# Second attention layer: row maxima moved into free rows of the queries, ones into free rows of the low keys

## Chip, cores and metric

The kernel runs on one NeuronCore of a Trainium2 chip. The metric is the device time of one execution in microseconds (us), lower is better. TensorE (PE) does the matmuls and has a separate row for its weight loads (PEld); VectorE (DVE), ScalarE (ACT) and GpSimd (POOL) do elementwise work; SyncE (SP), ACT and POOL issue DMA transfers.

## What is computed

Two attention layers over four samples of 1024 queries with 320 features and a context of 64 rows with 192 features. The first has 20 heads of 16, the second 8 heads of 40; the second uses 60 context rows as keys, and the last 4 rows for a second attention over channels, whose result is added. Cut to what matters for the change:

```python
# second layer, its main attention
query = hidden_states @ Wq
keyt, valt = enc @ Wk, enc @ Wv                # enc: 60 context rows
scores = einsum('bhqd,bhkd->bhqk', qh, kh) * d ** -0.5   # 8 heads, d = 40
hs = softmax(scores, axis=-1) @ vh
...
out = (hs + ca_hs2) @ Wout + b_out + residual
```

## The kernel before

Everything lies with features on partitions and queries along the free axis, in halves of 512 queries, so there are eight halves: two for each of four samples. Precision is kept by splitting numbers into a high and a low part (`H`, `L`): a product is high x high + high x low + low x high, three matmuls that add up in one PSUM bank.

**The scores of the second layer.** The 8 heads lie in three tiles `t` of queries `q1H`, `q1L`, with 3, 3 and 2 heads of 40 rows: 120, 120 and 80 of 128 rows are used. Keys are block matrices `KB1H` and `KB1L` (high and low), one slot of 64 columns per head and tile. A pair of heads `p` (0 to 3) fills one bank of 128 keys x 512 queries; pair 1 spans two tiles, so `COMBOS` lists five (tile, pair) products. `scores1` on PE does three matmuls for each, and one more for each pair: `ones1[:, p]` x `nmaxT1`. This adds minus the row maximum of each head to all its keys, so that the exponential on ACT stays in range.

**Where the maxima come from.** `maxima1` multiplies queries and high keys (queries on partitions), DVE reduces over keys to `nmax1` (128 x 8), `shift1` on PE transposes four of these into the bank `maxT` (8 x 512), and `shift1` on ACT copies it to `nmaxT1`. `scores1` on PE waits for that copy. Behind the four pairs, ACT takes exponentials (L803) and PE sums them (`sums1`, L1398), then DVE takes a reciprocal (L1051), and so on.

**What sets the order.** Each engine runs its own queue in order, and the same lists of steps, written out by hand, set it on all of them: `START`, then three turns of a loop over `STEADY` (its entries marked 1 belong to the next sample), then `LAST`. The second layer of one half runs between steps of the first layer (`project0`, `maxima0`, `attend0`, `output0`) of a later half, and between `channel_maxima`, pairs of matmuls for the channel attention that DVE reduces. Banks are handed out in rings in the order of the list: three banks for the first layer, four for the second. PE fills a bank only when the use before it has been read. `hold` steps are matmuls with no use but to keep PE busy.

The second layer's scores stand at four kinds of place:
- A: sample 0, half 0, in `START` (from 99 us of the profile)
- B: half 1 of samples 0, 1 and 2, in the loop (from 151, 303 and 456 us)
- C: half 0 of samples 1, 2 and 3, at the end of the loop (from 264, 417 and 567 us)
- D: sample 3, half 1, in `LAST` (from 604 us)

The DMA queues around them: at the start and at B, SP copies the first layer's queries into the stacked tile `QS` (L510), 64 KB each; in START ACT issues a third of these (`third_rows`, L721). POOL loads the next half's input, 768 KB (`load_x`, L599). The ones are loaded with the last group of constants and rounded by ACT (L690).

Of the kernel before, what the change touches and what calls it, by code (L numbers as in the profile page):

```python
# [173 lines left out]
def names_of(steps):  # L174

    for name in ring1_order(steps):
        if name[0] == "fin":
            yield from ((*name, t) for t in range(3))
        else:
# [60 lines left out]
        ("channel_maxima", 0), ("shift1", 1), ("channel_maxima", 1), ("scores1", 1, 0), ("channel_maxima", 2),  # L240
# [17 lines left out]
         ("second", ("W1", "ones1", "mKB1", "mCAS", "OH1", "E1", "bo1", "EX")))  # L258
# [5 lines left out]
def layers(nc, a, scr, out):  # L264

    with ExitStack() as ctx:
# [33 lines left out]
        ones1 = loaded("ones1_sb", "ones1", [P, PAIRS1, P])  # L300
# [9 lines left out]
        nmaxT1 = sb("nmaxT1", [P, HALF], F32R)  # L310
# [155 lines left out]
        def _(sp):  # L466
# [4 lines left out]
            def load_first(part):  # L471
                for group, names in LOADS_OF[part]:
                    for k in names:
# [4 lines left out]
                        if k in ("ones0", "ones1"):  # L478
                            sp.wait_ge(cleared, 2)
# [188 lines left out]
        def _(act):  # L668
# [984 lines left out]
```

## Time and profile before

| | |
|---|---|
| median of 3 runs | 673.63 us (670.0 to 678.27) |
| the profiled execution | 673.65 us |
| its span, first to last instruction | 672.0 us |
| mean granted clock of TensorE, share of full speed | 0.958 |
| busy: PE, PEld, DVE, ACT, POOL | 91%, 64%, 54%, 44%, 14% |
| instructions | 10795 |

Busy shares are means over stages with different limits. The timeline lists instructions in order of time, merged where alike; the chain of waits goes back from the last instruction to what released it at each step. "SPq" and "ACTq" are DMA issues, which do not count as busy. A DMA's landing is counted from the start of its issue.

### The profile page before, as it was taken

How to read it: one execution, taken by the hardware profiler on the slowest of the kernel's cores; microseconds unless marked ns; L12 is line 12 of the kernel's file. 1: busy time of each engine (PE TensorE's matmuls, PEld its weight loads, DVE VectorE, ACT ScalarE, POOL GpSimd, SP SyncE). 2: the span in 40 equal slices, each digit the busy share in tenths (PEclk: the TensorE clock that was granted, in tenths of full speed). 3: DMA queues.
4: the chain of work that ended last, by engine and by line, in shares of the span. 5: the costliest groups of instructions: out<-in, count | busy, mean ns of one | idle time of the engine just before them, and what ended most of it. 6: DMA issues, size and time to landing. Idle time of an engine off the chain costs nothing.

```text
span 672.0 us, 10795 instructions
## 1 busy us (share of the span) xinstructions
PE 612.4 (91%) x3763; PEld 429.9 (64%) x3763; DVE 360.5 (54%) x658; ACT 293.8 (44%) x587; POOL 97.2 (14%) x79
## 2 busy tenths in 40 slices
PE   6999979898999998998999998998999988989795
PEld 4766765675657765675657765676557765665474
DVE  4656461757673446457573545458673545457504
ACT  2334426433464453532464454443465464523261
POOL 5151600050040020050031010031031010000000
PEclk8899989999899979998899979999999999999898
DMA  8955460025101341015100341015200340000002
GB/s 257 280 138 207 113 159 2 8 49 143 46 3 36 89 125 60 19 38 144 48 1 24 95 131 60 1 45 145 58 1 21 99 131 13 1 12 1 0 2 78
DMA packets 35279, 48.43 MB, mean 72 GB/s; under 512 B 13139, under 2 KB 17667, under 8 KB 35232
## 3 DMA queue, kind: packets, MB, share of 16 engines
q1 hardware_dynamic: 33024, 41.72, 22.9%
q0 software_dynamic: 1248, 4.72, 2.3%
q10 hardware_dynamic: 960, 1.31, 0.8%
q8 instruction: 36, 0.59, 0.4%
q14 instruction: 11, 0.09, 0.0%
HBM read 17.85 MB, written 9.60 MB: 41 GB/s over the span
## 4 chain that ended last, share of the span: by engine, by line
PE 72%; DVE 11%; ACT 6%; issue 5%; DMA 3%; SPq 1%; POOL 1%; ACTq 0%; DVEq 0%; POOLq 0%
PE bank L1210 52%; PE bank L1435 7%; PE bank L1299 3%; DVE nmax L973 3%; PE bank L1143 2%; DMA QS<-nmaxT 1%; ACT recH L751 1%; PE bank L1253 1%; DMA X_sb<-in_xT 1%; DVE nmax L1045 1%; PE bank L1158 1%; DVE cmax L1077 1%; PE bank L1479 1%; ACT XH L708 1%; PE bank L1398 1%
## 5 line engine op out<-in xcount | busy, mean ns | idle before, releaser
L1077 DVE TENSOR_REDUCE cmax<-bank 128x1 f32<-128x512 f32 x96 | 60.6, 680 | 20.1 <-PE bank L1210 19.8
L832 ACT ACTIVATE PO<-bank 128x384 f32<-128x384 f32 x128 | 52.6, 507 | 25.6 <-PE bank L1210 25.3
L743 ACT ACTIVATE loaded_P<-bank 128x512 f32<-128x512 f32 x80 | 43.0, 599 | 44.7 <-PE bank L1210 44.3
L658 POOL TENSOR_TENSOR XL<-X_sb,XH 128x1024 fp32r<-128x1024 f32 x8 | 18.9, 2359 | 260.5 <-ACT XH L708 260.5
L973 DVE TENSOR_REDUCE nmax<-bank 128x8 f32<-128x512 f32 x64 | 40.8, 680 | 18.0 <-PE bank L1210 18.0
L1435 PE MATMUL bank<-PO,X1N_sb 128*64 128x192 f32 x512 | 48.5, 332 | 0.0
L1435 PEld LDWEIGHTS bank<-PO,X1N_sb 128*64 128x64 f32 x512 | 34.0, 136 | 11.5 <-issue 7.9
L1210 PE MATMUL bank<-GS_sb,CAS_sb 127*128 127x512 f32 x96 | 36.6, 448 | 3.3 <-DMA GS_sb<-q1H 2.3
L1210 PE MATMUL bank<-PO,V_sb 128*128 128x512 f32 x80 | 38.5, 630 | 0.0
L1037 DVE TENSOR_TENSOR q1L<-bank,q1H 128x512 fp32r<-128x512 f32 x24 | 16.6, 691 | 39.1 <-ACT q1H L784 39.1
L1210 PE MATMUL bank<-QS,KS_sb 116*128 116x512 f32 x80 | 29.9, 450 | 8.3 <-DMA QS<-nmaxT 4.3
L1025 DVE SCALAR_TENSOR_TENSOR X_sb<-bank,bo_sb,X_sb 128x512 f32<-128x512 f32 x24 | 18.0, 749 | 33.3 <-PE bank L1210 33.2
L715 ACT CAST q0H<-bank 128x512 fp32r<-128x512 f32 x24 | 14.1, 587 | 49.1 <-PE bank L1210 49.1
L803 ACT ACTIVATE PO<-bank 128x512 f32<-128x512 f32 x32 | 19.2, 599 | 32.4 <-PE bank L1210 32.3
L1210 PE MATMUL bank<-CAS_sb,GS_sb 128*128 128x384 f32 x128 | 31.6, 358 | 0.8 <-DMA CAS_sb<-cmaxT 0.3
L751 ACT ACTIVATE recH<-rec,group_rows 128x128 fp32r<-128x128 f32 x64 | 20.4, 391 | 25.2 <-DVE rec L1051 24.2
L1210 PE MATMUL bank<-KB0H_sb,q0H 128*128 128x512 f32 x64 | 25.3, 459 | 6.4 <-DVE nmax L973 5.9
L784 ACT CAST q1H<-bank 128x512 fp32r<-128x512 f32 x24 | 14.1, 591 | 37.5 <-PE bank L1210 37.5
L1210 PE MATMUL bank<-XH,Wq0H 128*128 128x512 f32 x72 | 26.5, 423 | 3.3 <-issue 3.3
L1210 PE MATMUL bank<-q0H,Wo0H 128*128 128x512 f32 x72 | 25.5, 409 | 3.0 <-ACT q0H L765 2.6
L1210 PEld LDWEIGHTS bank<-CAS_sb,GS_sb 128*128 128x128 f32 x128 | 22.3, 188 | 8.7 <-ACT PO L832 4.0
L1210 PEld LDWEIGHTS bank<-GS_sb,CAS_sb 127*128 127x128 f32 x96 | 18.4, 200 | 14.3 <-issue 4.7
(178 smaller groups left out, 1300.4 us busy)
## 6 DMA issues: line engine op xcount, KB each, us to landing
QS<-q0H SPq DMA_DIRECT2D x156, 64.0 KB, 2.0
X_sb<-in_xT POOLq DMA_DIRECT2D x6, 768.0 KB, 6.5
QS<-q0L SPq DMA_DIRECT2D x64, 64.0 KB, 2.0
out_T<-x1T SPq DMA_DIRECT2D x8, 512.0 KB, 3.3
X_sb<-in_xT SPq DMA_DIRECT2D x2, 768.0 KB, 8.9
QS<-q0H ACTq DMA_DIRECT2D x20, 64.0 KB, 6.4
QS<-nmaxT SPq DMA_DIRECT2D x8, 160.0 KB
scratch_V<-early_V SPq DMA_DIRECT2D x1, 1280.0 KB, 7.6
```

Source lines behind the costliest of these rows:

```text
L658: nc.gpsimd.tensor_tensor(XL[:], X[:, 0:2, half(s)], XH[:, 0:2].bitcast(F32), ALU.subtract)\
L743: R0.read(nc.scalar.activation(P0[:, i], R0.bank("sT", s, i)[:], ACT.Exp, scale=SCALE0), "sT", s, i)
L751: nc.scalar.activation(recH[:, c], rec[:], ACT.Copy, scale=group_rows[:, c:c + 1]).then_inc(rec_hi, 1)
L803: R1.read(nc.scalar.activation(P1[:, p], R1.bank("sT", s, p)[:], ACT.Exp, scale=SCALE1), "sT", s, p)
L832: R1.read(nc.scalar.activation(PCA[:, n % CSLOTS], R1.bank("csT", p, kt)[:, 0:PC], ACT.Exp, scale=SCALE1), "csT", p, kt)
L973: R0.read(nc.vector.tensor_reduce(nmax0[:, qt, 8 * t:8 * t + 8], R0.bank("max", s, qt, t)[:].rearrange("p (h k) -> p h k", k=NK), axis=AX. ...
L1025: R0.read(nc.vector.scalar_tensor_tensor(x, R0.bank("wo", s, t)[:], bo0[:, t:t + 1], x, ALU.add, ALU.add), "wo", s, t)
L1037: R1.read(nc.vector.tensor_tensor(q1L[:, t], R1.bank("q", s, t)[:], q1H[:, t].bitcast(F32), ALU.subtract), "q", s, t)
L1077: R1.read(nc.vector.tensor_reduce(cmax2[:, m, s:s + 1], R1.bank("cmax", m, s)[:], axis=AX.X, op=ALU.max), "cmax", m, s)
L1210: last = nc.tensor.matmul(ring.bank(*name)[0:rows, 0:cols], lhsT, rhs, start=(i == 0), stop=(i == len(parts) - 1))
L1299: last = nc.tensor.matmul(sums0[32 * c:32 * c + 32, 0:P], OH0[:, p], P0[:, p, P * c:P * c + P], start=(p == 0), stop=(p == PAIRS0 - 1))
L1435: last = nc.tensor.matmul(sums1[64 * i:64 * i + 64, 0:C], X1N[:, kt, head:head + 64], PCA[:, n % CSLOTS, C * i:C * i + C], start=(kt == 0) ...
```

## The change

The product of ones and maxima no longer has a matmul of its own. The 120 or 80 used rows of a tile leave 8 or 48 unused. For each tile, ACT now copies the maxima to a small `nmaxT1` (8 x 512), waits for its own copy, and issues three DMA transfers that put the 3, 3 and 2 rows of maxima into `q1H` behind the query rows (`MAX1`). Once, in START, ones are put into the same rows of `KB1L`. The product of low keys and high queries runs over all 128 rows and so adds the shift; the products with the high keys, and those of `maxima1`, take 120 or 80 rows, so that they do not touch the maxima. `scores1` on PE does the products of high keys first, then those of low keys, and in pair 0 waits for the three transfers between them; it no longer waits for the copy.

The ones take a new way in START: POOL clears rows 64 to 127 of the low keys' tile, SP loads the ones in three transfers behind the loads of the second layer's keys, and ACT rounds them (`set_ones1`) behind the first layer's third projection. POOL's low keys and PE's `weights_ready` wait for that. Two memsets on DVE, a load and a copy of the old tile go.

Five entries of the lists move: at A, `attend0` part 0 goes ahead of the scores; at B, `maxima0` part 0 and a `channel_maxima`; at C, one `output0`; at D, one `channel_maxima`.

```diff
 # lists of steps (START, STEADY twice, LAST), cut
-("maxima1", 0, 0, 3), ("hold", 0, 5), ("shift1", 0, 0), ("scores1", 0, 0, 0),
+("maxima1", 0, 0, 3), ("hold", 0, 5), ("shift1", 0, 0), ("attend0", 0, 1, 0), ("scores1", 0, 0, 0),
...
 # SP
+            def ones1():
+                sp.wait_ge(rows_clear, 1)
+                for t, (slots, pairs) in enumerate(((slice(0, 4), slice(0, 2)), (slice(4, 8), slice(1, 3)), (slice(8, 10), slice(3, 4)))):
+                    sp.dma_start(home["ones1"][MAX1[t], slots].rearrange("h s k -> h (s k)"),
+                                 a["ones1"][HEAD1[t]:HEAD1[t] + HEADS1[t], pairs].rearrange("h p k -> h (p k)")).then_inc(ones1_here, 16)
...
 # POOL, context_done
-                nc.gpsimd.memset(CAS[96:P].bitcast(F32), 0.0).then_inc(rows_clear, 1)
-                pool.wait_ge(rows_clear, 1)
+                for i, tile in enumerate((home["ones1"][64:P], CAS[96:P].bitcast(F32))):
+                    nc.gpsimd.memset(tile, 0.0).then_inc(rows_clear, 1)
+                    pool.wait_ge(rows_clear, i + 1)
 # POOL, keys1
+                    if isinstance(b, int) and i == 3:
+                        pool.wait_ge(ones1_set, 1)
...
 # ACT
+            def set_ones1():
+                act.wait_ge(ones1_here, 3 * 16)
+                nc.scalar.copy(KB1L[64:P], home["ones1"][64:P]).then_inc(ones1_set, 1)
...
             def shift1(b, s):
                 R1.wait_full(act, b, "maxT", s)
-                R1.read(nc.scalar.copy(nmaxT1[0:H1], R1.bank("maxT", s)[0:H1]), "maxT", s)
+                R1.read(nc.scalar.copy(nmaxT1[:], R1.bank("maxT", s)[0:H1]), "maxT", s)
+                R1.wait_read(act, b, "maxT", s)
+                for t in range(3):
+                    act.dma_start(q1H[MAX1[t], t].bitcast(F32), nmaxT1[HEAD1[t]:HEAD1[t] + HEADS1[t]].bitcast(F32))\
+                        .then_inc(shift1_here, 16)
...
 # PE
             def weights_ready():
...
-                pe.wait_ge(rows_clear, 1)
+                pe.wait_ge(rows_clear, 2)
+                pe.wait_ge(ones1_set, 1)
...
             def scores1(b, s, p):
                 if p == 0:
                     pe.wait_ge(blocks1_ready, b * 7 + 6)
-                    R1.wait_read(pe, b, "maxT", s)
-                parts = []
+                parts, behind = [], []
                 for i, (t, pair) in enumerate(COMBOS):
                     if pair == p:
+                        n = ROWS1[t]
                         kh = KB1H[:, 2 * i:2 * i + 2].rearrange("p h k -> p (h k)")
                         kl = KB1L[:, 2 * i:2 * i + 2].rearrange("p h k -> p (h k)")
-                        parts += [(kh, q1H[:, t]), (kh, q1L[:, t]), (kl, q1H[:, t])]
-                products(R1, b, ("sT", s, p), P, parts + [(ones1[:, p], nmaxT1[:])])
+                        parts += [(kh[0:n], q1H[0:n, t]), (kh[0:n], q1L[0:n, t])]
+                        behind.append((kl, q1H[:, t]))
+                products(R1, b, ("sT", s, p), P, parts + behind,
+                         lo=() if p else ((len(parts), shift1_here, (b * 2 + s) * 48 + 48),))
```

PE at place B, in the loop, before: from the transposes of the maxima (L1369) on; GS and CAS are the channel maxima. In these fences rows that only set registers, or that repeat the row ahead of them, are left out.

```order
L1369 MATMUL bank<-ident_sb,nmax 8x128 [waits l1_bank2_read,l1_bank3_read]
L1369 MATMUL bank<-ident_sb,nmax 8x128 x3
L1210 MATMUL bank<-GS_sb,CAS_sb 128x512 [waits l1_bank3_read,blocks1_ready,gs_here]
L1210 MATMUL bank<-GS_sb,CAS_sb 128x512 [waits l1_bank0_read]
L1210 MATMUL bank<-q1H,KB1H_sb 128x512 [waits l1_bank1_read,l1_bank2_read,blocks1_ready]
L1210 MATMUL bank<-q1L,KB1H_sb 128x512
L1210 MATMUL bank<-q1H,KB1L_sb 128x512
L1210 MATMUL bank<-nmaxT,ones_sb 128x512
```

PE at the same place after the change (line numbers shift by 19; KB0H is the first layer's `maxima0`):

```order
L1388 MATMUL bank<-ident_sb,nmax 8x128 [waits l1_bank2_read,l1_bank3_read]
L1229 MATMUL bank<-GS_sb,CAS_sb 128x512 [waits l1_bank3_read,blocks1_ready,gs_here]
L1229 MATMUL bank<-GS_sb,CAS_sb 128x512 [waits l1_bank0_read]
L1229 MATMUL bank<-KB0H_sb,q0H 128x512 [waits l0_bank0_read]
L1229 MATMUL bank<-KB0H_sb,q0H 128x512 [waits l0_bank1_read]
L1229 MATMUL bank<-GS_sb,CAS_sb 128x512 [waits l1_bank1_read,blocks1_ready,gs_here]
L1229 MATMUL bank<-GS_sb,CAS_sb 128x512 [waits l1_bank2_read]
L1229 MATMUL bank<-q1H,KB1H_sb 128x512 [waits l1_bank3_read,blocks1_ready]
L1229 MATMUL bank<-q1L,KB1H_sb 128x512
L1229 MATMUL bank<-q1H,KB1L_sb 128x512 [waits shift1_here]
```

The matmul of ones and maxima is gone, two of `maxima0` and two more channel maxima stand ahead of the scores, and the third product of the scores waits for the transfers (`shift1_here`), where the first had waited for the copy (`l1_bank2_read`).

ACT at place A, in START, before: the copy of the maxima (L796), then the exponentials of the second layer (L803, PO) and of the first (L743, loaded_P).

```order
L796 CAST nmaxT<-bank 8x512 [waits l1_bank3_full]
L803 ACTIVATE PO<-bank 128x512 [waits l1_bank0_full,l1_bank3_read]
L803 ACTIVATE PO<-bank 128x512 [waits l1_bank1_full]
L803 ACTIVATE PO<-bank 128x512 [waits l1_bank2_full]
L743 ACTIVATE loaded_P<-bank 128x512 [waits sums0_done,l0_bank2_full]
```

ACT at the same place after the change:

```order
L811 CAST nmaxT<-bank 8x512 [waits l1_bank3_full]
L814 DMA q1H<-nmaxT 3x512 [waits l1_bank3_read]
L814 DMA q1H<-nmaxT 3x512
L814 DMA q1H<-nmaxT 2x512
L758 ACTIVATE loaded_P<-bank 128x512 [waits sums0_done,l0_bank2_full]
L758 ACTIVATE loaded_P<-bank 128x512 [waits l0_bank0_full]
L758 ACTIVATE loaded_P<-bank 128x512 [waits l0_bank1_full]
L758 ACTIVATE loaded_P<-bank 128x512 [waits l0_bank2_full]
L822 ACTIVATE PO<-bank 128x512 [waits l1_bank0_full,l1_bank3_read]
```

Three DMA issues stand behind the copy, the first of them waiting for it, and the first layer's four exponentials now come before the second layer's.

PE at place A, before: from the transposes on; QS and KS are the first layer's scores.

```order
L1369 MATMUL bank<-ident_sb,nmax 8x128 [waits l1_bank3_read,l1_bank2_read]
L1210 MATMUL bank<-q1H,KB1H_sb 128x512 [waits l1_bank0_read,l1_bank3_read,blocks1_ready]
L1210 MATMUL bank<-q1L,KB1H_sb 128x512
L1210 MATMUL bank<-q1H,KB1L_sb 128x512
L1210 MATMUL bank<-nmaxT,ones_sb 128x512
L1210 MATMUL bank<-q1H,KB1H_sb 128x512 [waits l1_bank1_read]
```

PE at place A after the change:

```order
L1388 MATMUL bank<-ident_sb,nmax 8x128 [waits l1_bank3_read,l1_bank2_read]
L1229 MATMUL bank<-QS,KS_sb 128x512 [waits blocks0_ready,third_here,l0_bank2_read,stack_here,l0_bank1_read]
L1229 MATMUL bank<-QS,KS_sb 128x512 [waits l0_bank0_read,shift_here0]
L1229 MATMUL bank<-QS,KS_sb 128x512 [waits l0_bank1_read]
L1229 MATMUL bank<-QS,KS_sb 128x512 [waits l0_bank2_read,shift_here1]
L1229 MATMUL bank<-q1H,KB1H_sb 128x512 [waits l1_bank0_read,blocks1_ready]
L1229 MATMUL bank<-q1L,KB1H_sb 128x512
L1229 MATMUL bank<-q1H,KB1L_sb 128x512 [waits shift1_here]
L1229 MATMUL bank<-q1H,KB1H_sb 128x512 [waits l1_bank1_read]
```

The four scores of the first layer have moved ahead of the second layer's; the fourth of them waits for a bank (`l0_bank2_read`) that ACT frees by the exponential of the first.

## Rows read from the trace of the kernel before

**Rows 1.** The page: busy us (share) by engine; the chain's shares.

```profile
PE 612.4 (91%) x3763; PEld 429.9 (64%) x3763; DVE 360.5 (54%) x658; ACT 293.8 (44%) x587; POOL 97.2 (14%) x79
PE 72%; DVE 11%; ACT 6%; issue 5%; DMA 3%; SPq 1%; POOL 1%; ACTq 0%; DVEq 0%; POOLq 0%
```

**Rows 2.** Instructions on the maxima's tile: ns min/median/max, first and last start.

```profile
L1210 PE MATMUL bank<-nmaxT,ones_sb x32: 389/394/398, 100.6 to 610.6; 128*128 128x512 f32 x32
L796 ACT CAST nmaxT<-bank x8: 569/575/577, 99.1 to 603.9; 8x512 fp32r<-8x512 f32 x8
```

**Rows 3.** Timeline of START: start us, us, engine, line, [idle before].

```profile
78.89 0.63 PE L1210 MATMUL bank<-X1H,W1H 128*128 128x512 f32 x2
79.09 0.59 ACT L715 CAST q0H<-bank 128x512 fp32r<-128x512 f32 x1 [1.27 <-PE bank L1210]
...
85.48 0.49 PE L1210 MATMUL bank<-KB0H_sb,q0H 128*128 128x512 f32 x1 [2.03 <-DVE nmax L973]
```

**Rows 4.** Chain of waits at A: start us, us, what.

```profile
99.09 0.71 issue
...
106.89 1.08 PE bank L1398 x32
```

**Rows 5.** Timeline of B, first time.

```profile
151.38 0.80 POOL L599 DMA_DIRECT2D X_sb<-in_xT  x1 [0.68 <-POOL KS_sb L625]
151.56 0.57 ACT L796 CAST nmaxT<-bank 8x512 fp32r<-8x512 f32 x1
...
152.43 1.29 DVE L1077 TENSOR_REDUCE cmax<-bank 128x1 f32<-128x512 f32 x2
...
153.00 0.39 PE L1210 MATMUL bank<-nmaxT,ones_sb 128*128 128x512 f32 x1
...
154.86 0.62 PE L1210 MATMUL bank<-GS_sb,CAS_sb 127*128 127x512 f32 x2
...
157.19 0.63 PE L1210 MATMUL bank<-KB0H_sb,q0H 128*128 128x512 f32 x2
...
161.81 0.94 DVE L1051 RECIPROCAL rec<-bank 128x128 f32<-128x128 f32 x1
```

**Rows 6.** Chain of waits at C, first time.

```profile
264.18 0.71 issue
264.89 6.52 PE bank L1210 x27
```

**Rows 7.** Timeline of D.

```profile
601.83 1.22 PE L1210 MATMUL bank<-GS_sb,CAS_sb 127*128 127x512 f32 x2 [2.34 <-DMA GS_sb<-q1H]
...
603.94 0.58 ACT L796 CAST nmaxT<-bank 8x512 fp32r<-8x512 f32 x1 [5.27 <-PE bank L1369]
...
611.67 1.08 PE L1398 MATMUL bank<-PO,OH_sb 128*32 128x128 f32 x32 [0.22 <-ACT PO L803]
```

**Rows 8.** ACT's DMA issues in START (L721): ns min/median/max.

```profile
L721 ACTq DMA_DIRECT2D QS<-q0H x20: 514/612/862, 23.8 to 90.6; - x20
```

**Rows 9.** Landings, quiet: ACT's from 79 to 83 us, SyncE's from 163 to 168 us.

```profile
DMA to landing us min/median/max: 2.3/2.3/2.4
...
DMA to landing us min/median/max: 2.0/2.0/2.0
```

**Rows 10.** Landings beside a load: SyncE's from 151.5 to 154 us, ACT's at 85.3.

```profile
DMA to landing us min/median/max: 2.0/4.6/5.0
...
DMA to landing us min/median/max: 5.7/5.7/5.7
```

**Rows 11.** Stretches: PE, PEld, DVE, ACT, POOL busy, granted clock, DMA share, GB/s.

```profile
86.00:88.00 2.00, 1.83 (x6) 1.57 (x7) 2.00 (x5) 0.00 (x0) 0.00 (x0) 0.60 0.85 166
88.00:90.00 2.00, 2.00 (x7) 1.57 (x6) 0.41 (x1) 0.00 (x0) 0.00 (x0) 0.54 0.96 342
...
120.00:122.00 2.00, 0.57 (x3) 0.19 (x1) 2.00 (x6) 1.61 (x5) 0.00 (x0) 1.00 0.00 0
...
603.00:605.00 2.00, 2.00 (x8) 1.22 (x6) 1.58 (x4) 0.58 (x1) 0.00 (x0) 0.50 0.00 0
```

More of the change, by code:

```diff
@@ L54 @@
 ROWS1 = [3 * D1, 3 * D1, 2 * D1]
+MAX1 = [slice(3 * D1, 3 * D1 + 3), slice(3 * D1, 3 * D1 + 3), slice(2 * D1, 2 * D1 + 2)]
 HEADS1 = [3, 3, 2]
@@ L257 @@
          ("values", ("Wq1T", "Wv1", "mV1", "W2", "tok")),
-         ("second", ("W1", "ones1", "mKB1", "mCAS", "OH1", "E1", "bo1", "EX")))
+         ("second", ("W1", "mKB1", "mCAS", "OH1", "E1", "bo1", "EX")))
 LOADS_OF = LOADS[0:6], LOADS[6:8], LOADS[8:]
@@ L477, in load_first @@
                             continue
[L478 to L480 removed]
+                        if k == "ones0":
+                            sp.wait_ge(cleared, 1)
+                        dst = home[k][SHIFT] if k == "ones0" else home[k][:]
                         sp.dma_start(dst, a[k]).then_inc(here[group], 16)
@@ L639, in keys1 @@
                 tiles1 = (slice(0, 4), slice(4, 8), slice(8, 10))
-                for i, (dst, x, y) in enumerate(key_blocks(KB1H, KT1[:, 0], mKB1, tiles1)
-                                                + key_blocks(KB1L, KT1[:, 1], mKB1, tiles1)):
+                low = [(dst[0:n], x[0:n], y[0:n]) for (dst, x, y), n in zip(key_blocks(KB1L, KT1[:, 1], mKB1, tiles1), ROWS1)]
+                for i, (dst, x, y) in enumerate(key_blocks(KB1H, KT1[:, 0], mKB1, tiles1) + low):
+                    if isinstance(b, int) and i == 3:
+                        pool.wait_ge(ones1_set, 1)
                     nc.gpsimd.tensor_tensor(dst, x, y, ALU.mult).then_inc(blocks1_ready, 1)
@@ L689, in tables @@
                     act.wait_ge(here["second"], here_all["second"])
-                    nc.scalar.copy(ones1[:], home["ones1"][:]).then_inc(tables_ready, 1)
                     nc.scalar.copy(EX[:], home["EX"][:]).then_inc(tables_ready, 1)
                     nc.scalar.copy(E1[:], home["E1"][:]).then_inc(tables_ready, 1)
+            def set_ones1():
+                act.wait_ge(ones1_here, 3 * 16)
+                nc.scalar.copy(KB1L[64:P], home["ones1"][64:P]).then_inc(ones1_set, 1)
             def tokens_split():
@@ L855, in spread @@
                     R1.read(nc.scalar.copy(P3S[:, s], R1.bank("cexp", s)[0:96]), "cexp", s)
-            run(act, {"split_query": split_query, "split_weights": split_weights, "tables": tables, "tokens_split": tokens_split,
+            run(act, {"split_query": split_query, "split_weights": split_weights, "tables": tables, "set_ones1": set_ones1, "tokens_split": tokens_split,
                       "context_done": context_done, "handover": handover, "split0": split0, "split1": split1, "project0": project0, "third_rows": third_rows, "shift0": shift0,
@@ L881, in clear @@
                 nc.vector.memset(recH[:].bitcast(F32), 0.0).then_inc(warm_ready, 1)
-                for tile, value in ((home["ones0"][96:P], 0.0), (home["ones1"][:], 0.0), (nmaxT1[:].bitcast(F32), 0.0),
-                                    (GS[96:P].bitcast(F32), 1.0)):
+                for tile, value in ((home["ones0"][96:P], 0.0), (GS[96:P].bitcast(F32), 1.0)):
                     nc.vector.memset(tile, value).then_inc(cleared, 1)
@@ L1359, in maxima1 @@
                     last = nc.tensor.matmul(R1.bank("max", s, qt)[:, 192 * t:192 * t + n],
-                                            q1H[:, t, P * qt:P * qt + P],
-                                            KB1H[:, first:first + HEADS1[t]].rearrange("p h k -> p (h k)"), start=True,
+                                            q1H[0:ROWS1[t], t, P * qt:P * qt + P],
+                                            KB1H[0:ROWS1[t], first:first + HEADS1[t]].rearrange("p h k -> p (h k)"), start=True,
                                             stop=True)
```

17 lines of the change are left out of this document (8 added, 9 removed), and 16 rows, old and new, of tables (START, STEADY).

## Prediction

> **What bounds the kernel now.** I read the page first: TensorE (PE) is busy 91% of a span of 672.0 us, and the chain that ended last lies on PE for 72% and on VectorE (DVE) for 11% [rows 1]. So a matmul that goes away counts in full where PE sets the pace, and a wait on PE counts in full too. Next I asked for the tile of the maxima. The products of ones and maxima are 32 matmuls of 128x512, four for each half of 512 queries, and the copy of the maxima out of PSUM runs eight times at 575 ns [rows 2]. Then I followed the timeline and the chain of waits at the scores of the second layer, in the four kinds of place named above: A (START, 99 us), B (half 1 of the first three samples, from 151 us), C (half 0 of the last three, from 264 us) and D (LAST, 604 us).
>
> Everywhere the scores run back to back on PE: from 153.00 to 154.86 eight matmuls start, 0.233 us each [rows 5]. Ahead of the first one PE idles until the copy of the maxima is done, for 0.71 us at A [rows 4]. Right behind the scores, PE waits for the last exponential at A and C, and at B the reductions of DVE set the pace up to the reciprocal at 161.81 [rows 5].
>
> **What is removed.** 32 matmuls at 0.233 us are 7.4 us of PE (0.93 us for each half), less than their 394 ns each because they overlap. The copy of the ones, two memsets and a load go from the start, where loads are waited for; they cost nothing. Fewer rows in the other matmuls (120 or 80 of 128) leave the count of columns as it is, and I cost that at nothing.
>
> **What is added at every half.** Maxima reach the products by three transfers that ScalarE (ACT) issues one after the other, each waiting in line on ACT's sequencer. The median issue of ACT is 612 ns [rows 8]. The first can start when the copy is done, so with the copy starting at c and lasting 0.575 us [rows 2], the issues start at about c + 0.62, c + 1.23 and c + 1.84. In a quiet stretch a transfer of 64 KB lands 2.0 us after its issue began, 2.3 us on ACT's queue beside others [rows 9]. The new ones carry 4 to 6 KB, so I take 2.0, and the last lands at c + 3.85. PE may do two matmuls of scores ahead of the wait and whatever the new order puts there. Behind the wait stand 13 matmuls, 3.0 us. Nothing shows a transfer so small, so below 2.0 I have no row; above stand the cases with a load in flight.
>
> **A.** Copy at 99.1 [rows 2], issues until 101.6, landing at 103.0 to 103.2. The order now has the first four scores of the other layer ahead, but their fourth needs a bank that ACT frees by an exponential, and ACT comes to it only behind the three issues: 101.6 + 0.6, so PE sits idle from 99.85 to 102.25. Then come that matmul and two of the scores (0.7 us), the wait to 103.2, and 15 matmuls to 106.7. With the last exponential (0.6 us) the sums start at about 107.55, against 106.89 [rows 4]: 0.65 us later at full clock. After an idle of 2.03 us the granted clock fell to half (1.2 GHz) [rows 3, 11]: 0.60 and 0.54 in two stretches of 2 us, so (0.40 + 0.46) x 2 = 1.7 us of work lost. An idle of 1.43 us (PE busy 0.57 us of 2) kept 1.00 [rows 11]. The 2.4 us here are nearer to the first; about 1.4 us of the loss fall on work. I take +2.0, bounds 0.65 and 2.0.
>
> There is one more wait at A's entry. PE may not begin the second layer's projection until the ones are set, a cast that stands behind the cast of 79.09 on ACT and ends near 80.35, where PE had gone on at 78.89. That is 1.5 us, covered by the 2.03 us that PE waits for DVE at 85.48 anyway [rows 3]. If the cover failed it would cost 1.5 us; I take nothing.
>
> **B, three times.** Here the input of the next half (768 KB) is issued by GpSimd at 151.38, just ahead of the copy at 151.56 [rows 5]. The new issues start at 152.2, 152.8 and 153.4. SyncE's transfers of those moments landed after 4.6 us in the median, up to 5.0, and ACT's own transfer of 85.3, issued just behind such a load, after 5.7 [rows 10]. So the load holds the others back, whichever queue they are in. The Trainium skill (DMA: Bandwidth & Descriptors, Queues, rings and completion order) says that a DMA engine takes turns between the queues that have work, packet by packet. By that rule a small transfer on ACT's queue would pass after a packet or two and the sum would be that of the first rival; the 5.7 us do not agree with it.
>
> The quiet landing of the third is 155.4, SyncE's longest gives 158.4; I take 156.4, as the three bring few bytes and have nothing ahead of them in their queue. Ahead of the wait PE does a pair of channel maxima, two maxima of the other layer, another pair and two scores, until 153.6: the bank of the first score is free when DVE has read at 153.1 [rows 5]. Idle 2.8 us, so the clock falls, and with the part of 1.7 us left at 156.4 I add 1.4. Scores end at 156.4 + 3.0 + 1.4 = 160.8, where they ended at 157.19. But DVE has meanwhile done two pairs that it did later before. From 161.0 it has five reductions of 0.64 us (a pair takes 1.29 [rows 5]) ahead of the reciprocal, which starts at about 164.2 with its gaps, against 161.81: +2.4. Bounds: 155.4 at full clock gives 0, and 158.4 with 0.7 us of half clock gives 162.1 and +3.9. Three times: +7.2.
>
> **C, three times.** No transfer is in flight. The transposes end at 264.18 [rows 6], the copy starts at 264.2, the landing is at 268.07. One output of the other layer, 8 matmuls, moves ahead (264.2 to 266.06), two scores end at 266.5, idle 1.5 us, then 13 matmuls from 268.1 to 271.1; before, the stretch ended at 271.41, its last 0.17 us being the drain [rows 6]. So -0.1 each. The idle is nearest to the 1.43 us that kept the clock; if the clock falls, it is +1.6. I take -0.1: -0.3 in all.
>
> **D.** Copy at 603.94 [rows 7], landing at 607.8. PE does two pairs of channel maxima and two scores until 605.9, the first of them at half clock, as before; idle 1.9 us. The 19 matmuls to the end of the stretch (13 and three pairs) last 4.4 us, and the sums start near 612.6 instead of 611.67 [rows 7]: +0.9. An idle of 2.34 us ahead of this very place brought a clock of 0.50 [rows 7, 11], and 1.9 is nearer to that than to 1.43; +1.5 for it, so +2.4, bounds 0.9 and 2.4.
>
> **The sum.** 2.0 + 7.2 - 0.3 + 2.4 = +11.3 us on the profiled execution's 673.65 (span 672.0 and 1.65 around it), that is 685.0; the median of the runs shown, 673.63, is the same to 0.02 us. The saved 7.4 us are inside these terms: without the transfers' waits the change would pay.
>
> **The rivals.** (1) The small transfers slip past the load and the clock holds: B costs 0, A 0.65, C -0.3, D 0.9, so 673.65 + 1.3 = 675. For it: they have 2 or 3 rows and their own queue, and idles of 1.43 us kept the clock. Against it: 5.7 us on that queue. The rule of the skill quoted at B speaks for it. (2) The load holds them to the end and the clock falls everywhere: B 3.9 x 3, C 1.6 x 3, A 3.5 with the wait for the ones, D 2.4: +22.4, so 696. For it: SyncE's 5.0 us, and the many idles. (3) Not slower: the transfers are hidden at every place. It decides at landing: if issue and landing of the third take no longer than the work ahead of the wait (about 2 us from the copy's start at B, C and D, instead of 3.85), 7.4 us of matmuls and the idles ahead of the first score (0.71 at A and three times at C [rows 4, 6], together 2.8) go: 663.4. Against it are the 612 ns of three issues alone, 1.84 us before the last one begins to travel.
>
> **How the numbers follow.** About 2%, 13.5 us, is what a measurement of this kernel can tell from no change: 660.1 to 687.1. My forecast with its neighbours (678 to 692) has 0.55, of which 0.21 lies above 687.1; rival 1 has 0.20, rival 2 0.15, rival 3 0.06, and 0.04 is left for what I did not see, half of it slower and half faster. So faster 0.02, within 0.34 + 0.20 + 0.06 = 0.60, slower 0.21 + 0.15 + 0.02 = 0.38. The range of 672 to 696 leaves out rival 3, about half of rival 2 and the rest, 0.17.
>
> **What would show it.** In the changed kernel's profile: issues of about 0.6 us on ACT behind each copy of the maxima; PE idle ahead of the first product of the low keys, about 2.8 us at B, 1.5 at C, 1.9 at D, ended by the transfer; at A an idle of 2.4 us ended by an exponential; landings of 4 to 5 us at B against 2 at C and D; a clock near 0.5 behind A, B and D and 1.0 behind C. If the three issues take less than 0.3 us each, or B's landings are about 2 us, the forecast is too high. If PE idles over 4 us at B, it is too low.

## The result and the profile after

| | before | after |
|---|---|---|
| median, us | 675.90 (670.0 to 678.27) | 694.15 (687.5 to 695.63) |
| ratio, 95% interval | 1 | 1.0298 (1.0252 to 1.0345) |
| the profiled execution, us | 673.65 | 695.63 |
| its span, us | 672.0 | 693.9 |
| mean granted clock of TensorE | 0.958 | 0.94 |

The change makes the kernel 3.0% slower. The ratio is taken from the runs in the fast state, so it is not the quotient of the two medians, which is 1.027. The two lines of the page that answer to [rows 1], of the changed kernel (busy time by engine; the chain that ended last):

```profile
PE 616.0 (89%) x3731; PEld 431.4 (62%) x3731; DVE 359.7 (52%) x656; ACT 294.0 (42%) x587; POOL 97.5 (14%) x80
PE 68%; DVE 10%; ACT 7%; DMA 6%; issue 5%; ACTq 2%; SPq 1%; POOL 1%; DVEq 0%; POOLq 0%
```

PE has 32 matmuls fewer and yet 3.6 us more of busy time, so the ones that are left ran slower. In the chain PE's share went from 72 to 68%, and DMA's from 3 to 6%. The new waits are in one row of the changed kernel's groups of instructions: busy us, mean ns, then the idle time ahead of them and what ended it.

```profile
L1229 PE MATMUL bank<-q1H,KB1L_sb 128*128 128x512 f32 x40 | 19.4, 523 | 18.7 <-DMA q1H<-nmaxT 18.7
```

ScalarE's new issues, in the view of the maxima's tile that answers to [rows 2] (ns min/median/max, first and last start):

```profile
L814 ACTq DMA_DIRECT2D q1H<-nmaxT x24: 601/669/1237, 100.0 to 625.4; - x24
```

TensorE waits 18.7 us for the three transfers, ahead of the first product with the low keys. The mean of these products is 523 ns, where the same 40 took 395 ns before: those at A, B and D run, in part, while the clock is low. The timelines of A, B, C and D, in this order, show the waits one by one:

```profile
82.84 0.71 PE L1229 MATMUL bank<-X1H,W1H 128*128 128x512 f32 x2 [1.73 <-ACT KB1L_sb L707]
...
99.39 0.57 ACT L811 CAST nmaxT<-bank 8x512 fp32r<-8x512 f32 x1 [2.53 <-PE bank L1388]
100.00 2.60 ACTq L814 DMA_DIRECT2D q1H<-nmaxT  x3
102.70 2.14 ACT L758 ACTIVATE loaded_P<-bank 128x512 f32<-128x512 f32 x4 [2.73 <-issue]
...
103.44 0.77 PE L1229 MATMUL bank<-QS,KS_sb 116*128 116x512 f32 x1 [3.38 <-ACT loaded_P L758]
...
155.84 0.80 POOL L609 DMA_DIRECT2D X_sb<-in_xT  x1 [0.67 <-POOL KS_sb L635]
156.02 0.57 ACT L811 CAST nmaxT<-bank 8x512 fp32r<-8x512 f32 x1
...
156.62 2.02 ACTq L814 DMA_DIRECT2D q1H<-nmaxT  x3
...
163.04 0.80 PE L1229 MATMUL bank<-q1H,KB1L_sb 128*128 128x512 f32 x1 [4.62 <-DMA q1H<-nmaxT]
...
273.08 0.57 ACT L811 CAST nmaxT<-bank 8x512 fp32r<-8x512 f32 x1 [3.52 <-PE bank L1388]
273.69 2.05 ACTq L814 DMA_DIRECT2D q1H<-nmaxT  x3
...
276.90 0.50 PE L1229 MATMUL bank<-q1H,KB1L_sb 128*128 128x512 f32 x1 [1.53 <-DMA q1H<-nmaxT]
...
627.16 0.50 PE L1229 MATMUL bank<-q1H,KB1L_sb 128*128 128x512 f32 x1 [1.80 <-DMA q1H<-nmaxT]
```

The last of the three issues begins 0.6 us before the merged issue row ends. At C that is at 275.13, and PE goes on 1.77 us later. At B it is at 158.04, and PE goes on 5.00 us later, with GpSimd's load of X issued 0.2 us ahead of the copy. At A ScalarE's exponentials stand behind three issues, and PE waits for one of the exponentials. PE's clock falls behind the waits at A and B. The stretches of A, B and C (PE, PEld, DVE, ACT, POOL busy, granted clock, DMA share, GB/s):

```profile
102.00:104.00 2.00, 0.56 (x1) 0.50 (x2) 0.00 (x0) 1.30 (x3) 0.00 (x0) 0.52 0.02 5
104.00:106.00 2.00, 2.00 (x6) 1.61 (x5) 0.00 (x0) 1.26 (x3) 0.00 (x0) 0.50 0.04 8
106.00:108.00 2.00, 2.00 (x6) 1.52 (x6) 0.00 (x0) 0.18 (x1) 0.00 (x0) 0.50 0.00 0
108.00:110.00 2.00, 2.00 (x9) 1.56 (x7) 0.00 (x0) 1.36 (x3) 0.00 (x0) 0.77 0.00 0
158.00:160.00 2.00, 0.43 (x2) 0.00 (x0) 2.00 (x5) 0.00 (x0) 0.00 (x0) 1.00 0.96 317
160.00:162.00 2.00, 0.00 (x0) 0.00 (x0) 0.56 (x1) 0.00 (x0) 0.00 (x0) 0.53 0.90 244
162.00:164.00 2.00, 0.96 (x2) 0.83 (x3) 0.00 (x0) 0.06 (x1) 0.00 (x0) 0.50 0.47 127
164.00:166.00 2.00, 2.00 (x6) 1.55 (x5) 0.00 (x0) 0.53 (x1) 0.00 (x0) 0.50 0.39 98
166.00:168.00 2.00, 2.00 (x8) 1.57 (x8) 0.00 (x0) 1.16 (x2) 0.00 (x0) 0.76 0.42 107
...
277.00:279.00 2.00, 2.00 (x9) 1.64 (x10) 0.00 (x0) 0.76 (x2) 0.00 (x0) 1.00 0.00 0
```

In PE's wait at B the DMA engines are 96 and 90% busy, with the load and with SyncE's transfers. PE works on at half clock until about 167 at B, until 109 at A; at C the clock stays at 1.00.

By place, each counted from the start of the copy of the maxima (the sums at A, C and D, the reciprocal at B, where DVE set the pace in the kernel before), in us:

| place | before | after | change | predicted |
|---|---|---|---|---|
| A | 7.77 | 11.96 | +4.2 | +2.0 |
| B, three times | 10.25, 10.26, 10.26 | 15.35, 15.41, 15.40 | +5.1 each | +2.4 each |
| C, three times | 8.04 | 7.96, 7.92, 7.90 | -0.1 each | -0.1 each |
| D | 7.73 | 10.24 | +2.5 | +2.4 |

That is 4.2 + 15.4 - 0.3 + 2.5 = 21.8 us. The copy at A is 0.3 us later too, and the spans differ by 21.9. These are the profiled executions; by the ratio the change costs about 20 us.

### The profile page after: what moved, and what is told of

The parts are those of the page before. It is cut to its first block, busy times and chain, and to the rows that moved or that the text cites. A ratio compares the mean times of both kernels' runs of the same rounds, so it can differ in the third digit from the quotient of the medians.

```text
span 693.9 us, 10769 instructions
## 1 busy us (share of the span) xinstructions
PE 616.0 (89%) x3731; PEld 431.4 (62%) x3731; DVE 359.7 (52%) x656; ACT 294.0 (42%) x587; POOL 97.5 (14%) x80
## 4 chain that ended last, share of the span: by engine, by line
PE 68%; DVE 10%; ACT 7%; DMA 6%; issue 5%; ACTq 2%; SPq 1%; POOL 1%; DVEq 0%; POOLq 0%
PE bank L1229 49%; PE bank L1457 7%; DMA q1H<-nmaxT 3%; PE bank L1318 3%; PE bank L1161 2%; DVE nmax L991 2%; ACTq L814 2%; DMA X_sb<-in_xT 1%; ACT recH L766 1%; DMA QS<-nmaxT 1%; PE bank L1272 1%; DVE nmax L1063 1%; PE bank L1176 1%; PE bank L1501 1%; ACT XH L723 1%
## 5 line engine op out<-in xcount | busy, mean ns | idle before, releaser
L1229 PE MATMUL bank<-q1H,KB1L_sb 128*128 128x512 f32 x40 | 19.4, 523 | 18.7 <-DMA q1H<-nmaxT 18.7
L1229 PEld LDWEIGHTS bank<-QS,KS_sb 116*128 116x128 f32 x80 | 15.6, 202 | 20.7 <-DMA QS<-nmaxT 9.3
```

The lines of the kernel that those rows point to most:

```text
L1229: last = nc.tensor.matmul(ring.bank(*name)[0:rows, 0:cols], lhsT, rhs, start=(i == 0), stop=(i == len(parts) - 1))
```

## The experiments

The theory to test: TensorE waits for the landing of the transfers, the landing is late at B because of the load of X, at A the issues stand ahead of exponentials, and each long wait is followed by work at half clock. Against it stand three rivals: the moved entries of the tables cost the time themselves; the three issues in line are the cost and the load has no part in it; the low clock is most of the loss. Each kernel ran beside the kernel before, 1 to 4 on one chip, 5 to 8 on a second, 9 and 10 on a third; between these groups the ratios compare better than the medians.

| experiment | median, us | ratio to before, 95% interval |
|---|---|---|
| 1 order tables alone | 666.01 | 0.9899 (0.9839 to 0.9960) |
| 2 one transfer in three | 681.23 | 1.0126 (1.0065 to 1.0187) |
| 3 load behind the landing | 679.87 | 1.0101 (1.0041 to 1.0161) |
| 4 SyncE issues at A and C | 692.09 | 1.0273 (1.0212 to 1.0334) |
| 5 no transfer | 658.86 | 0.9819 (0.9758 to 0.9880) |
| 6 PE kept busy at B | 684.59 | 1.0197 (1.0138 to 1.0255) |
| 7 high keys first | 682.33 | 1.0154 (1.0103 to 1.0204) |
| 8 experiments 3, 4 and 7 together | 669.61 | 0.9936 (0.9899 to 0.9973) |
| 9 as 8, a semaphore for each transfer | 658.97 | 0.9816 (0.9777 to 0.9855) |
| 10 the change, tables of before | 705.52 | 1.0487 (1.0437 to 1.0538) |

**Experiment 1: the order tables alone.** Into the kernel before go the moved entries and nothing else. They are six: at A part 1 of `attend0` too goes ahead of the last pair of scores. Cut to A and C:

```diff
-("shift1", 0, 0), ("scores1", 0, 0, 0), ("scores1", 0, 0, 1), ("scores1", 0, 0, 2), ("attend0", 0, 1, 0),
+("shift1", 0, 0), ("attend0", 0, 1, 0), ("scores1", 0, 0, 0), ("scores1", 0, 0, 1), ("scores1", 0, 0, 2),
...
-("shift1", 1, 0), ("scores1", 1, 0, 0), ("output0", 1, 1, 1),
+("shift1", 1, 0), ("output0", 1, 1, 1), ("scores1", 1, 0, 0),
```

> The kernel before with the change's order tables alone: no transfer into spare rows, no ones in the low keys, the products of ones and maxima still there. Theory 1 (TensorE waits for the landing of the three transfers): the tables cost next to nothing, so the time is that of the kernel before within 2 us, with no idle of TensorE over 1 us behind the copy of the maxima at B. Rival 2 (the moved entries themselves stall or drop the clock): the moved work costs several us at each B, so 5 to 12 us of the change's 18 to 22 are here already.

It took 666.01 us, 7 us less than the kernel before. Both expectations miss: the tables cost nothing, and they gain by themselves. The timeline at C shows how:

```profile
260.91 0.62 PE L1210 MATMUL bank<-q0L,Wo0H 128*128 128x512 f32 x2
261.37 0.39 PE L1210 MATMUL bank<-q1H,KB1H_sb 128*128 128x512 f32 x1
...
266.79 0.97 PE L1398 MATMUL bank<-PO,OH_sb 128*32 128x128 f32 x28 [0.86 <-ACT PO L803]
```

An output of the other layer stands where PE idled 0.71 us for the copy [rows 6], and the scores follow on it without a gap. With the copy at 259.71 the sums start 7.1 us behind it instead of 8.0. Counted as in the table above, A gains 0.5, B 0.6 three times, C 1.0 three times, and D loses 0.3: 5 us of the 7. In the two profiled executions the copy at A is 1.9 us earlier as well (97.24 against 99.13), ahead of every moved entry, so this part is not the tables'. The rest is not traced to a place. The rival on the tables falls.

**Experiment 2: one transfer in place of three.** The maxima of five of the eight heads are left out.

```diff
-                for t in range(3):
+                for t in range(1):
...
-                         lo=() if p else ((len(parts), shift1_here, (b * 2 + s) * 48 + 48),))
+                         lo=() if p else ((len(parts), shift1_here, (b * 2 + s) * 16 + 16),))
```

> The change with one transfer in each half in place of three; the maxima of five of the eight heads are left out. Theory 1 (landing): at C and D two issues of about 0.7 us fall away, so the idle of 1.5 us at C shrinks to 0.1 to 0.3 us; at B the one transfer still waits for the big load of X, so the idle shrinks by no more than 1.4 us from 4.6, 4.0 and 3.8; at A it shrinks by the third issue and part of the second, 1 to 1.4 us. In all 7 to 9 us faster than the change. Rival 3 (the three issues in a row are the cost, the load is not): the landing comes about 2.1 us after the issue at every place, idle of B under 1 us, 4 to 5 us won at each B with its clock, 16 to 20 us faster than the change.

The timelines of the first B and the first C:

```profile
152.46 0.71 ACTq L814 DMA_DIRECT2D q1H<-nmaxT  x1
...
157.39 0.50 PE L1229 MATMUL bank<-q1H,KB1L_sb 128*128 128x512 f32 x1 [3.12 <-DMA q1H<-nmaxT]
...
268.52 0.70 ACTq L814 DMA_DIRECT2D q1H<-nmaxT  x1
...
270.46 0.50 PE L1229 MATMUL bank<-q1H,KB1L_sb 128*128 128x512 f32 x1 [0.26 <-DMA q1H<-nmaxT]
```

The same transfer lets PE go 1.94 us behind its issue at C and 4.93 us at B. So the issues in line cost 1.3 us of the wait at C, but at B a single transfer still leaves an idle of 3.1, 3.1 and 3.3 us. The kernel gained 12 to 13 us on the change (by the ratio and by the median), more than the 7 to 9 of the theory and less than the 16 to 20 of the rival: the waits shrank as the theory had it (A from 3.38 to 2.02), and I had not counted that less time at half clock follows a shorter wait.

**Experiment 3: the load behind the landing.** GpSimd issues X's second half when the three transfers have landed.

```diff
             def load_x(b, s):
                 pool.wait_ge(x1_here, b * 2 + s)
                 pool.wait_ge(x1_lo, b * 4 + 2 * s - 2)
+                if s:
+                    pool.wait_ge(shift1_here, b * 96)
```

> The change with one wait more: GpSimd issues the 768 KB load of X's second half only when the three transfers of that half have landed. Theory 1: with nothing in flight beside them the transfers land as at C, so TensorE's first low-key product starts 3.8 to 4.0 us behind the copy at B in place of 6.2 to 7.0, its idle there falls from 4.6, 4.0 and 3.8 us to about 1.5, the clock falls less or not at all, and the kernel is 8 to 12 us faster than the change, 682 to 686 us. If the load has nothing to do with it (the transfers' own time or their issue is the cost), B stays as it is and the time does too, or rises as the next half's X comes later.

It took 679.87 us, 13 to 14 less than the change and more of a gain than the 8 to 12 expected. The second B:

```profile
308.26 2.02 ACTq L816 DMA_DIRECT2D q1H<-nmaxT  x3
...
309.05 1.60 SPq L512 DMA_DIRECT2D QS<-q0H  x2
...
311.56 0.50 PE L1231 MATMUL bank<-q1H,KB1L_sb 128*128 128x512 f32 x1 [1.48 <-DMA q1H<-nmaxT]
...
312.15 0.80 POOL L611 DMA_DIRECT2D X_sb<-in_xT  x1 [5.32 <-DMA q1H<-nmaxT]
```

With the load out of the way PE goes on 3.89 us behind the copy at all three B, where it was 7.02, 6.36 and 6.21, and idles 1.48 or 1.49 us. SyncE's own transfers still run in this stretch, so they are not what held the small ones back. At the second and third B the clock stayed at 1.00 and the sums came 8.3 us behind the copy; at the first it fell for about 3 us behind an idle of the same length, and the sums came after 9.8. So the load is the cause of the late landing. Of the 5.3 us that the sums at B had lost it accounts for 5.0 at two of the three, and for 3.3 at the first.

**Experiment 4: SyncE issues for A and C.**

```diff
 # SP, new; ACT keeps the second halves
+            def shift1(b, s):
+                if s:
+                    return
+                R1.wait_read(sp, b, "maxT", s)
+                for t in range(3):
+                    sp.dma_start(q1H[MAX1[t], t].bitcast(F32), nmaxT1[HEAD1[t]:HEAD1[t] + HEADS1[t]].bitcast(F32))\
+                        .then_inc(shift1_here, 16)
```

> The change with the transfers of the first halves (places A and C) issued by SyncE in place of ScalarE. Theory 1 for A (ScalarE's three issues of 1.2, 0.7 and 0.6 us stand ahead of the exponentials that TensorE's next attend step waits for): the idle of 3.4 us at A falls to 1 us or less, or moves to the low-key product where the landing sets it, and A's low half clock gets shorter: 2 to 4 us faster than the change there; C as it was within 0.3 us. If A's loss is the landing alone, nothing moves and the time is that of the change within 1 us.

The timeline at A:

```profile
98.37 2.01 ACT L766 ACTIVATE loaded_P<-bank 128x512 f32<-128x512 f32 x4
98.49 2.09 SPq L573 DMA_DIRECT2D q1H<-nmaxT  x3
99.09 0.47 PE L1238 MATMUL bank<-QS,KS_sb 116*128 116x512 f32 x1 [0.54 <-ACT loaded_P L766]
...
101.72 0.50 PE L1238 MATMUL bank<-q1H,KB1L_sb 128*128 128x512 f32 x1 [1.69 <-DMA q1H<-nmaxT]
```

The exponentials go at once, and the idle of 3.38 us becomes one of 0.54 and one of 1.69 us at the low-key product. The sums at A come 10.1 us behind the copy in place of 12.0, and the ratio is 0.25 points lower, 1.7 us: just under the 2 to 4 expected. So some 1.8 us of A's loss were ScalarE's issues; the rest is the landing, and a clock that fell here too.

**Experiment 5: no transfer and no wait.** The maxima are left out of the scores of layer two.

```diff
-                R1.wait_read(act, b, "maxT", s)
-                for t in range(3):
-                    act.dma_start(q1H[MAX1[t], t].bitcast(F32), nmaxT1[HEAD1[t]:HEAD1[t] + HEADS1[t]].bitcast(F32))\
-                        .then_inc(shift1_here, 16)
...
-                         lo=() if p else ((len(parts), shift1_here, (b * 2 + s) * 48 + 48),))
+                         lo=())
```

> The change with no transfer and no wait for one: the low-key products read the spare rows as they stand, so the maxima are left out of the scores of layer two. It is the bound for a change whose transfers cost nothing. Theory 1: what separates it from the run with the order tables alone (666.0) is the 32 products of ones and maxima, at C 0.85 us in each half by the distance from the first low-key product to the sums (4.96 us with them, 4.14 us with one transfer), so 7 us less: 657 to 661 us, and all of the 28 us from there to the change is what the transfers cost. If the ones behind the low keys or the lost column of maxima cost by themselves, it stays over 664 us.

It took 658.86 us. With the tables alone the median is 666.01, so by the medians the 32 products are worth 7.15 us; by the ratios (0.9899 and 0.9819) it is 5.4 us, and counted by place 6.6. The ones behind the low keys cost nothing that can be seen. From here to the change lie 1.0298 - 0.9819 = 4.8%, some 32 us: the price of the transfers in a kernel that would otherwise have gained 12 to 15.

**Experiment 6: PE kept busy at B.** 24 matmuls with no use stand ahead of the wait at B.

```diff
+                if p == 0 and s and not isinstance(b, int):
...
+                    hold(b, 24)
+                    pe.wait_ge(shift1_here, (b * 2 + s) * 48 + 48)
```

> The change with 24 products of nothing ahead of the wait at B, some 3.8 us of TensorE at full clock, in time that it waits anyway. The landing stays where it was, so what is won is the clock's share alone. Theory 1: the granted clock stays 1.00 around the wait; the sums of B, 13.2 us behind the copy, come 1.2 to 1.8 us sooner, 4 to 5 us in three, 687 to 690 us. Rival 4 (the low clock is most of the loss): B wins 3 us or more each, 10 us in all.

The timeline of the second B and its clock (columns as above):

```profile
310.48 4.36 PE L1176 MATMUL bank<-Wq0H 128*128 128x384 f32 x24
314.67 0.39 PE L1409 MATMUL bank<-q1H,KB1L_sb 128*128 128x512 f32 x1
```

```profile
312.00:314.00 2.00, 2.00 (x14) 2.00 (x13) 0.78 (x2) 0.00 (x0) 0.00 (x0) 1.00 0.98 302
314.00:316.00 2.00, 2.00 (x11) 1.76 (x10) 0.00 (x0) 0.60 (x1) 0.00 (x0) 1.00 0.50 128
```

The low-key product follows the 24 without a gap, 6.42 to 6.44 us behind the copy, so they and not the landing set its start; in the change it was 6.53 in the mean. The clock stays at 1.00. The sums come 10.75, 10.71 and 10.75 us behind the copy in place of 13.18, 13.23 and 13.22: 2.47 us in the mean, of which 0.1 is the start and 2.37 are the clock's. That lies between what the theory (1.2 to 1.8) and the rival (3 or more) gave. The kernel took 684.59 us, 1.0 points below the change. So half clock is nearly half of B's loss of 5.1 to 5.3 us, and the late landing the rest. The half clock hangs on the wait: behind the shorter one of experiment 3 it stayed away at two of the three B.

**Experiment 7: high keys first.** The ten products of high keys of all four pairs go ahead of the wait, the five of low keys behind it; four `channel_maxima` entries move, one at B and three at D, so that the four banks follow each other.

```diff
+                    for pair in range(PAIRS1):
+                        R1.wait_free(pe, b, "sT", s, pair)
+                        for i, (lhsT, rhs) in enumerate(parts_of(pair)[0]):
+                            nc.tensor.matmul(R1.bank("sT", s, pair)[:], lhsT, rhs, start=(i == 0), stop=False)
+                    pe.wait_ge(shift1_here, (b * 2 + s) * 48 + 48)
```

> The change with the ten high-key products of all four pairs of heads ahead of the wait, and the five low-key products behind it; nothing leaves the three transfers or the load. Eight more products of 0.21 to 0.24 us, some 1.9 us, cover a part of each wait: theory 1: the idle at C and D (1.5 and 1.8 us) is gone, that at B falls by 1.9 from 4.6, 4.0 and 3.8 us, A stays, as its idle is behind ScalarE's exponentials. 12 us with nothing for the clock, up to 16 with it: 677 to 682 us. If the order of the products has no room (banks of the scores not free in time), C and D keep 1 us or more of idle and the time is over 686 us.

682.33 us, just above the 677 to 682 expected. At C and D PE no longer waits for the transfers; at B 3.1, 2.9 and 3.1 us stay, more than expected. What I had not seen is in the timeline of C:

```profile
271.69 1.32 PE L1411 MATMUL bank<-q1H,KB1L_sb 128*128 128x512 f32 x5
272.18 2.06 ACT L821 ACTIVATE PO<-bank 128x512 f32<-128x512 f32 x4 [3.92 <-PE bank L1411]
274.47 0.75 PE L1428 MATMUL bank<-PO,OH_sb 128*32 128x128 f32 x20 [1.47 <-ACT PO L821]
```

All four banks become full at once, so ScalarE's four exponentials follow one another only then, and the sums wait 1.47 us for the last, against 0.86 in the change. At A, expected to stay, the sums come 0.8 us later than in the change.

**Experiment 8: all three edits together.**

> The change with three edits: the ten high-key products ahead of the wait, GpSimd's load of X's second half behind the landing of the transfers, and the transfers of the first halves issued by SyncE. Theory 1: every landing is then 2 us behind its issue and covered by the ten products, ScalarE's exponentials at A have nothing ahead of them: idle of under 0.5 us at all eight places, 659 to 664 us, below the kernel before by 1 to 2 % and at or just below the kernel before with the order tables alone (666.0). If a landing is not covered, 1 us or more stays at B or A and the time is 666 to 672 us.

669.61 us: the other case of the expectation. Idle ahead of the low-key product is 2.5 us in all, 1.4 of them at the first B, and the sums' wait for the exponentials is 6.0 us in the whole kernel, against 3.8 in the change. It is 0.6% below the kernel before, but not below the order tables alone (0.9899).

**Experiment 9: a semaphore for each transfer.** High keys go one pair ahead only, and each pair waits for the transfer that it reads:

```diff
-                    for pair in range(PAIRS1):
+                for pair in ((0, 1), (2,), (3,), ())[p]:
                     R1.wait_free(pe, b, "sT", s, pair)
...
-                    pe.wait_ge(shift1_here, (b * 2 + s) * 48 + 48)
+                t = (0, 1, None, 2)[p]
+                if t is not None:
+                    pe.wait_ge(shift1_here[t], (b * 2 + s) * 16 + 16)
```

> As the run with the three edits together (669.6), but each of the three transfers has a semaphore of its own, and the high-key products go one pair ahead in place of all ten: pair 0 waits for the first transfer alone, pair 1 for the second, pair 3 for the third. Theory 1: the first transfer lands some 2.5 us behind the copy (so the run with one transfer alone), which the products of two pairs cover, and ScalarE's four exponentials start sooner, so the sums at C come 6.2 to 6.4 us behind the copy in place of 6.7, at B 7 in place of 7.8: 0.5 us won at each C and D, 0.7 to 1 us at B and A, 5 us in all, 662 to 666 us, that is 1 to 2 % below the kernel before and level with the order tables alone or just under. If the exponentials do not set the sums, no change from 669.6 within 1.5 us.

658.97 us, 1.8% below the kernel before and below the 662 to 666 expected. Its row of the low-key products, and the second B, where they follow without a wait:

```profile
L1426 PE MATMUL bank<-q1H,KB1L_sb 128*128 128x512 f32 x40 | 14.0, 411 | 0.9 <-DMA q1H<-nmaxT 0.7
```

```profile
298.16 0.39 PE L1420 MATMUL bank<-q1H,KB1H_sb 120*128 120x512 f32 x1
298.38 0.40 PE L1420 MATMUL bank<-q1L,KB1H_sb 120*128 120x512 f32 x1
...
298.88 0.51 PE L1426 MATMUL bank<-q1H,KB1L_sb 128*128 128x512 f32 x1
```

The idle of 18.7 us is 0.9, and the time is that of the kernel with no transfer at all (658.86). This is the version to keep: the same computation as the change, ahead of the kernel before and, by 656.82 to 661.98 us against 665.18 to 667.73, of its order tables alone (ratios 0.9816 and 0.9899, whose intervals overlap a little).

Where the gain comes from is shown in part only. The order of the products and the semaphores were changed together. Counted by place as above, experiment 9 gains 2.9 us on experiment 8 and 0.9 on the order tables alone. Most of the rest lies where the work is the same: from the reciprocal at B to the copy at C it takes 100.1, 100.1 and 99.1 us, in experiment 8 102.4 each time, in experiment 1 100.9, 102.4 and 102.4, and the mean granted clock of the whole execution is 0.976 in place of 0.958 and 0.960. Why the clock falls less there stays open.

**Experiment 10: the change with the tables of before.**

```diff
 # START, STEADY and LAST as in the kernel before, with the two entries for the ones
-("shift1", 1, 0), ("output0", 1, 1, 1), ("scores1", 1, 0, 0),
+("shift1", 1, 0), ("scores1", 1, 0, 0), ("output0", 1, 1, 1),
```

> The change with the order tables of the kernel before: the transfers, the ones and the wait as in the change, and nothing put between the turn of the maxima and the scores. The tables alone took 7 us off the kernel before. Theory 1: without them the wait at A, B, C and D has that much less beside it, so idle at C is 2.4 to 2.8 us in place of 1.5, its clock falls behind it as at D, and the time is 6 to 14 us above the change, 700 to 708 us. Rival 2 (the tables are part of the loss): the time is below the change.

```profile
L1229 PE MATMUL bank<-q1H,KB1L_sb 128*128 128x512 f32 x40 | 20.2, 543 | 32.7 <-DMA q1H<-nmaxT 32.7
```

705.52 us, in the range. Without cover the idle ahead of the low-key products is 32.7 us in place of 18.7; at C it is 3.4 us, more than the 2.4 to 2.8 expected, and the clock falls behind it, as expected (0.50 from 277 to 283 us). With the transfers the tables are worth 11 to 13 us (1.0487 against 1.0298), without them 7.

## Why the prediction was wrong

The direction was right, and 694.15 us lies inside the range, near its upper end, but the size was not right: +11.3 us were forecast for the profiled execution, and +21.9 came. So the forecast held a change within 2% more likely (0.60) than a slower kernel (0.38), and the measured interval, 1.0252 to 1.0345, lies above 2%.

- **What bounds the kernel, and what is removed.** Right. The 7.4 us of products are worth 5.4 to 7.2 between experiments 1 and 5.
- **Issue and quiet landing.** At C PE goes on 3.82 us behind the copy, where 3.85 was forecast. That is partly luck: the issues take 0.60 to 0.70 us, so the third begins 0.2 us later than forecast, and it lets PE go 1.77 us later where 2.0 was taken. Not seen was that ScalarE's first issue takes 1.24 us.
- **The wait for the ones.** Right: PE idles 1.73 us at 81.11, its wait of 2.03 us at 85.48 [rows 3] is gone, and the copy at A is 0.3 us later.
- **C.** Right: idle 1.53, 1.50 and 1.48 us, clock 1.00, -0.1 us each.
- **D.** Right: idle 1.80 us where 1.9 was forecast, a lower clock behind it, +2.5.
- **B, the step that failed.** "I take 156.4, as the three bring few bytes and have nothing ahead of them in their queue." That put PE's restart 3.0 us behind the last issue and 4.84 us behind the copy. It was 7.02, 6.36 and 6.21 us, 1.7 more in the mean. The rows beside the same kind of load, 4.6 us in the median for SyncE and 5.7 on ACT's queue [rows 10], were at hand and were overruled by an argument on size; 5.00, 4.34 and 4.20 came. Experiment 2 showed that a single transfer of 6 KB waits just as long (4.9 us), and experiment 3 that the load is the cause. The second mis-sized term is the clock: 1.4 us were added for it, 2.37 came (experiment 6). The prediction took the whole loss of a fall as the 1.7 us of [rows 11], part of it hidden in the idle. At the first B the four stretches from 160 to 168 us had a clock of 0.53, 0.50, 0.50 and 0.76, which is 2 x (0.47 + 0.50 + 0.50 + 0.24) = 3.4 us: the low clock lasted twice as long. Together 1.69 + 0.97 = 2.7 us, which is what lies between +2.4 and +5.1. Three times 2.7 is 8 of the 10.6 us that were missing; A has 2.2 more.
- **A.** The mechanism was right (PE waits for an exponential behind three issues), its size was not: +4.2, outside the bounds of 0.65 to 2.0. The issues ended 3.2 us behind the copy and not 2.5, the idle was 3.38 us and not 2.4, and the four stretches from 102 to 110 had a clock of 0.52, 0.50, 0.50 and 0.77. That is 2 x (0.48 + 0.50 + 0.50 + 0.23) = 3.4 us lost, 0.7 of them in the idle: 2.7 on work, and 1.4 had been taken.
- **The rivals.** Rival 1 fell: nothing slipped past the load. Rival 2's 696 us is close to the 695.6 of the profile, but not by its own parts: its price for B (3.9, where its own 162.1 gives 3.7) and for A (3.5) was too low, and C's clock did not fall. Rival 3 was not this kernel's case; experiment 9 nearly brought it about, and the kernel then came in under its 663.4, though not by the idles of that rival alone.
- **The rule on the queues.** Beside the load the last of three let PE go 5.00, 4.34 and 4.20 us behind its issue, 1.75 to 1.9 without it. The packets in the trace show where the time goes: at the first B, ACT's queue moves none from 156.6 to 160.5 us, while GpSimd's moves 195 and SyncE's 146; its first packet starts at 160.54, 3.9 us behind the first issue and 0.3 us ahead of the load's last. At C the first packet starts 1.3 us behind the issue. The Trainium skill (DMA: Bandwidth & Descriptors, Queues, rings and completion order) says that a DMA engine takes turns between queues packet by packet; by it a small transfer of another queue would land about as in a quiet stretch. The trace does not agree with what I drew from the rule; why ACT's packets start so late stays open.
- **The moved entries.** Their cover was counted at each place; that they gain in the kernel before (7 us by the median, 5 of them by place), and so could have been had without the transfers, was not seen.

## What to carry to other kernels

A small transfer on the path costs what is in flight when it is issued: find the bulk loads of that moment first, and take the landing from the rows beside one, as here neither a small size nor a queue of its own helped; then move the load behind the landing, as experiment 3 did with one wait. Price a wait of TensorE together with the clock behind it, which here nearly doubled B's. And where a change brings a new order with it, measure the order alone: here it was about half of what the whole could gain. The other half came with experiment 9, but at the waits themselves only a small part of it can be found.

## What the runs showed of the hardware

- A transfer of 3 rows on ScalarE's queue let its waiter go 4.9 us behind its issue beside a load of 768 KB issued by GpSimd, and 1.9 us without the load (experiment 2). SyncE's stream of 64 KB transfers did not hold it back (experiment 3).
- ScalarE's first issue of these transfers took 1.24 us in the change, at A. In experiment 4, where its first came at B, that one took 1.50 us; all others took 0.60 to 0.72. SyncE's first took 0.72, its others 0.60 to 0.78. Why the first one is longer stays open. The row of ScalarE's issues in experiment 4 (ns min/median/max):

```profile
L823 ACTq DMA_DIRECT2D q1H<-nmaxT x12: 601/676/1497, 153.3 to 622.2; - x12
```

- TensorE kept a clock of 1.00 at C behind idles of 1.53, 1.50 and 1.48 us, while in experiment 3 it fell behind one of 1.49 at the first B and not behind 1.48 at the other two. At A it fell behind 1.69 us in experiment 4, and stayed at 1.00 behind 2.02 us in experiment 2. From the length of the idle alone, up to 2 us, the fall could not be told. The stretches of experiment 2 at A:

```profile
100.00:102.00 2.00, 0.27 (x1) 0.30 (x2) 0.00 (x0) 1.01 (x3) 0.00 (x0) 1.00 0.22 47
102.00:104.00 2.00, 2.00 (x10) 1.61 (x10) 0.00 (x0) 1.59 (x4) 0.00 (x0) 1.00 0.03 8
```
